# Context products in fp32 with 512 moving weight columns, and two of seven row-sum additions on DVE

## The edit

- The context keys and values are multiplied in fp32, with the normalised context stationary and 512 columns of the unsplit weights moving. Keys come out by token and are transposed by TensorE; the high and low parts of the context and of its weights fall away.
- One half of the context values is multiplied ahead of the key transposes and one behind the layer norm's transposes; three filler products (keep_warm) there are removed.
- The context and first feed-forward weights are loaded inside the head loop, the others at other points, at other addresses.
- The splits of the output, cross-query and first feed-forward weights stand in the last two head pairs; those of the second output weights move from GpSimd to DVE, ahead of the new rows.
- In each of the first seven pairs two of the seven additions (keys steps 1 and 7) move from GpSimd to DVE.
- The last pair's sums are multiplied before the output product, and the layer-norm statistics of a row tile follow its new rows directly.
- GpSimd rotates the context keys before it adds the bias, and the last split of ScalarE (w2) stands ahead of the cross-attention loop.

Addresses, signals and small reorderings are left out below.

```diff
+DVE_ADDS = (1, 7)
...
+                if t == 0:
+                    sp.dma_start(m.wkc[:], io["w_ctx_k"]).then_inc(s.wkc_in.sem, 16)
+                if t == 1:
+                    sp.dma_start(m.wvc[:], io["w_ctx_v"]).then_inc(s.wvc_in.sem, 16)
+                if t == 2:
+                    sp.dma_start(m.w1_raw[:], by_rows("ff_w1", KD)).then_inc(s.w1.loaded.sem, 16)
...
+            pv(HP - 1, KT - 1)
+            pe.wait_ge(*s.sum_read.at(HP - 2))
+            sum_rows(HP - 1)
             pe.wait_ge(*s.wo.lo.at(0))
             pe.wait_ge(*s.o_lo.at(HP - 3))
-            pv(HP - 1, KT - 1)
-            output(0, (0,), range(HP - 2))
-            pe.wait_ge(*s.sum_read.at(HP - 2))
-            sum_rows(HP - 1)
-            output(0, (1, 2, 3), range(HP - 2))
-            pe.wait_ge(*s.o_lo.at(HP - 2))
-            output(0, range(QT), (HP - 2,))
+            output(0, range(QT), range(HP - 2))
             pe.wait_ge(*s.o_lo.at(HP - 1))
-            output(0, range(QT), (HP - 1,))
-            parts = [(a, b, k) for k in range(2) for a, b in split_products(m.wkc_hi, m.wkc_lo, m.c_hi, m.c_lo)]
-            pe.wait_ge(*s.wkc.lo.at(0))
-            pe.wait_ge(*s.c_low.at(0))
+            output(0, range(QT), (HP - 2, HP - 1))
+
+            def context_product(n, half, weights):
+                for k in range(2):
+                    mm = nc.tensor.matmul(bank(n), m.c_y[0:KW[k], k], weights[0:KW[k], k, half * HALF:(half + 1) * HALF],
+                                          start=(k == 0), stop=(k == 1))
+                return mm
+
+            def context_values(half):
+                context_product(6 + half, half, m.wvc).then_inc(s.cv_mm.sem, 1)
+
+            pe.wait_ge(*s.wkc_in.at(0))
+            for half in range(2):
+                mm = context_product(2 + half, half, m.wkc)
+            mm.then_inc(s.ck_mm.sem, 1)
+            pe.wait_ge(*s.wvc_in.at(0))
+            pe.wait_ge(*s.o_read.at(HP - 1))
+            context_values(0)
+            pe.wait_ge(*s.ck_rows.at(0))
             for h in range(HP):
-                for i, (w, x, k) in enumerate(parts):
-                    mm = nc.tensor.matmul(bank(2)[:, h * M:(h + 1) * M], w[0:KW[k], k, h * P:(h + 1) * P], x[0:KW[k], k, 0:M],
-                                          start=(i == 0), stop=(i == len(parts) - 1))
-            mm.then_inc(s.ck_mm.sem, 1)
+                mm = nc.tensor.transpose(bank(2)[:, h * M:(h + 1) * M], m.c_kt[0:M, h * P:(h + 1) * P], m.ident[0:M, 0:M])
+            mm.then_inc(s.ck_turned.sem, 1)
             turn(2)
-            keep_warm(KEEP_WARM[0])
...
+            context_values(1)
...
+                    if t == HP - 1 and step == 0:
+                        low(s.wo, m.wo_lo, m.wo_raw, m.wo_hi)
+                    if t == HP - 1 and step or 0 <= t < HP - 1 and step in DVE_ADDS:
+                        add(t, step)
                     if t == HP - 1 and step == 3:
-                        low(s.wkc, m.wkc_lo, m.wkc_raw, m.wkc_hi)
+                        low(s.cq, m.cq_lo, m.cq_raw, m.cq_hi)
                     if t == HP - 1 and step == 6:
-                        low(s.wo, m.wo_lo, m.wo_raw, m.wo_hi)
-            divide(HP - 2)
-            low_outputs(HP - 2)
+                        low(s.w1, m.w1_lo, m.w1_raw, m.w1_hi)
             dve.wait_ge(*s.sum_mm.at(HP - 1))
             nc.vector.reciprocal(m.last_divisor[:], bank(WORK)).then_inc(s.recip.sem, 1)
+            divide(HP - 2)
             divide(HP - 1)
+            low_outputs(HP - 2)
             low_outputs(HP - 1)
-            low(s.cq, m.cq_lo, m.cq_raw, m.cq_hi)
+            low(s.wo2, m.wo2_lo, m.wo2_raw, m.wo2_hi)
...
-            low(s.w1, m.w1_lo, m.w1_raw, m.w1_hi)
             dve.wait_ge(*s.ck_swap.at(0))
...
-                    if 0 <= t < HP - 1 and step:
+                    if 0 <= t < HP - 1 and step and step not in DVE_ADDS:
                         add(t, step)
...
-            pool.wait_ge(*s.add.at(HP - 1))
-            low(s.wvc, m.wvc_lo, m.wvc_raw, m.wvc_hi)
             power(2)
+            pool.wait_ge(*s.ck_swap.at(0))
+            tensor(m.c_z_sw[:], m.c_z_sw[:], m.c_sin[:].unsqueeze(1).to_broadcast([P, HP, M]), ALU.mult).then_inc(s.ck_sin.sem, 1)
             pool.wait_ge(*s.ln_xn.at(2))
             pool.wait_ge(*s.late_bias_in.at(0))
+            pool.wait_ge(*s.ck_rope.at(0))
             tensor(m.x[:], m.x[:], rows(m.bo2), ALU.add).then_inc(s.x_bias.sem, 1)
-            pool.wait_ge(*s.ck_swap.at(0))
-            tensor(m.c_z_sw[:], m.c_z_sw[:], m.c_sin[:].unsqueeze(1).to_broadcast([P, HP, M]), ALU.mult).then_inc(s.ck_sin.sem, 1)
-            low(s.wo2, m.wo2_lo, m.wo2_raw, m.wo2_hi)
```

More of the change, by code:

```diff
@@ L107, in __init__ @@
         self.c_y = small("ctx_y", [2, P])
-        self.c_hi, self.c_lo = small("ctx_hi", [2, P], F32R), small("ctx_lo", [2, P], F32R)
         self.s_max, self.s_sum = ([small(f"{n}{u}", [QT, 2]) for u in range(2)] for n in ("cross_max", "cross_sum"))
@@ L133, in __init__ @@
         self.o_hi, self.o_lo = at("o_hi", 175, [HP, HALF], F32R), at("o_lo", 191, [HP, HALF], F32R)
[L135 to L138, removed]
+        self.wkc, self.wvc, self.wo_raw = at("wkc_sb", 69, [KD, MID]), at("wvc_sb", 77, [KD, MID]), at("wo_raw", 12, [HP, D])
+        self.c_kt = at("ctx_keys_by_token", 171, [MID])
+        self.wo_hi, self.wo_lo = at("wo_hi", 4, [HP, D], F32R), at("wo_lo", 12, [HP, D], F32R)
         self.bo2, self.b2 = at("cross_bias", 47, [D]), at("ff2_bias", 48, [D])
@@ L145, in __init__ @@
         self.c_z, self.c_z_sw = at("ctx_z", 105, [HP, M]), at("ctx_z_swap", 107, [HP, M])
[L146 to L150, removed]
+        self.cq_raw = at("cq_raw", 39, [KD, MID])
+        self.cq_hi, self.cq_lo = at("cq_hi", 51, [KD, MID], F32R), at("cq_lo", 39, [KD, MID], F32R)
+        self.cz = [at(f"cross_z{u}", kb, [HALF]) for u, kb in enumerate((149, 151, 69, 71))]
+        self.cz_sw = [at(f"cross_z_swap{u}", kb, [HALF]) for u, kb in enumerate((153, 155, 73, 75))]
+        self.cq = [at(f"cross_q{u}", kb, [HALF]) for u, kb in enumerate((157, 159, 161, 163, 77, 79, 81))]
         self.cp = [at(f"cross_probs{u}", 165 + 2 * u, [QT, 2, M]) for u in range(P_BUFS)]
         self.cp_t = [at(f"cross_probs_turned{u}", 101 + 2 * u, [HALF]) for u in range(2)]
-        self.wo2_raw, self.wo2_hi, self.wo2_lo = at("wo2_raw", 69, [HP, D]), at("wo2_hi", 77, [HP, D], F32R), at("wo2_lo", 69, [HP, D], F32R)
-        self.w1_raw, self.w1_hi, self.w1_lo = at("w1_raw", 109, [KD, F]), at("w1_hi", 59, [KD, F], F32R), at("w1_lo", 109, [KD, F], F32R)
-        self.w2_raw, self.w2_hi, self.w2_lo = at("w2_raw", 133, [TILES, D]), at("w2_hi", 39, [TILES, D], F32R), at("w2_lo", 133, [TILES, D], F32R)
+        self.wo2_raw, self.wo2_hi, self.wo2_lo = at("wo2_raw", 117, [HP, D]), at("wo2_hi", 125, [HP, D], F32R), at("wo2_lo", 117, [HP, D], F32R)
+        self.w1_raw, self.w1_hi, self.w1_lo = at("w1_raw", 85, [KD, F]), at("w1_hi", 59, [KD, F], F32R), at("w1_lo", 85, [KD, F], F32R)
+        self.w2_raw, self.w2_hi, self.w2_lo = at("w2_raw", 133, [TILES, D]), at("w2_hi", 109, [TILES, D], F32R), at("w2_lo", 133, [TILES, D], F32R)
         self.hidden = at("hidden", 149, [4, HALF])
@@ L193, in __init__ @@
                                                                        ("stat", "mom", "var", "rstd", "xn"))
-        self.c_turned, self.c_mod, self.c_low = c("ctx_turned", 2), c("ctx_mod", 4), c("ctx_low", 2)
+        self.c_turned, self.c_mod = c("ctx_turned", 2), c("ctx_mod", 2)
         self.ln_stat, self.ln_mom, self.ln_xn = c("ln_stat", QT), c("ln_mom", QT), c("ln_xn", QT)
@@ L216, in __init__ @@
         weight = lambda n: WeightSignals(dma(n + "_in"), c(n + "_hi_done"), c(n + "_lo_done"))
-        self.wkc, self.wvc, self.wo, self.cq = weight("wkc"), weight("wvc"), weight("wo"), weight("cq")
+        self.wo, self.cq = weight("wo"), weight("cq")
+        self.wkc_in, self.wvc_in = dma("wkc_in"), dma("wvc_in")
         self.wo2, self.w1, self.w2 = weight("wo2"), weight("w1"), weight("w2")
-        self.ck_mm, self.ck_read, self.ck_swap = c("ctx_k_mm"), c("ctx_k_read"), dma("ctx_swap", 2)
+        self.ck_mm, self.ck_rows, self.ck_turned = c("ctx_k_mm"), c("ctx_k_rows"), c("ctx_k_turned")
+        self.ck_read, self.ck_swap = c("ctx_k_read"), dma("ctx_swap", 2)
         self.ck_sin, self.ck_cos, self.ck_rope = c("ctx_sin_done"), c("ctx_cos_done"), c("ctx_rope", 2)
@@ L277, in build @@
     diagonal = lambda tile, h: tile[HEADS[h], :, h * DH:(h + 1) * DH]
-    ctx_v_ps = lambda h: (bank(3)[HEADS[h]], bank(6)[HEADS[h]])
+    ctx_v_ps = lambda h: (bank(6)[HEADS[h]], bank(7)[HEADS[h]])
     with nc.Block() as block:
@@ L349, in _ @@
                         sp.dma_start(m.divisor[HEADS[h]], inv_d[h].partition_broadcast(DH)).then_inc(s.inv_in.sem, 16)
+                if t == HP - 3:
+                    sp.wait_ge(*s.proj.at(HP - 1))
```

(100 more changed lines are left out.)

## The computation

```python
D, H, DH = 256, 16, 64          # model width, heads, head width; MID = H * DH = 1024
attn_in = _adaln(x, cond, ln1_w, ln1_b, g1_w, g1_b, b1_w, b1_b)
x = _attn(attn_in, attn_in, sa_wq, sa_wkv, sa_wo, sa_bo) + x
cross_in = _adaln(x, cond, ln1_w, ln1_b, g1_w, g1_b, b1_w, b1_b)
ctx_n = _ln(context, ca_lnc_w, ca_lnc_b)
x = _attn(cross_in, ctx_n, ca_wq, ca_wkv, ca_wo, ca_bo) + x
ffn_in = _adaln(x, cond, ln2_w, ln2_b, g2_w, g2_b, b2_w, b2_b)
h = jax.nn.gelu(ffn_in @ ff_w1 + ff_b1, approximate=False)
x = h @ ff_w2 + ff_b2 + x
# _attn: k, v = split(ctx @ wkv); q, k = rope(q), rope(k); softmax(q k^T / 8) v; then @ wo + bo
```

## The kernel as it stood

| | before |
| --- | --- |
| median of 3 runs | 399.22 us (398.9 to 430.42) |
| profiled execution | 402.38 us, span of its slowest core 400.6 us |
| PE busy | 362.3 us (90%) |
| DVE busy | 273.1 us (68%) |
| GpSimd (POOL) busy | 210.7 us (53%) |
| ScalarE (ACT) busy | 173.7 us (43%) |
| chain that ended last | PE 68%, DVE 22%, issue 5%, POOL 2%, DMA 2% |
| PE idle ahead of the scans (L449) behind DVE's row maxima | 11.8 us |

### Its profile

The page is one execution under the profiler, slowest core; times in us unless marked ns, Lnnn a source line. Parts: engine busy times, 40 slices in busy tenths (PEclk is TensorE's granted clock), DMA queues, the critical chain, the costliest instruction groups (busy, mean ns, idle before and its releaser), DMA issues.

```text
span 400.6 us, 4594 instructions; the slowest of 8 cores (391.3 to 400.6 us)
## 1 busy us (share of the span) xinstructions
PE 362.3 (90%) x1694; PEld 206.9 (52%) x1694; DVE 273.1 (68%) x321; ACT 173.7 (43%) x230; POOL 210.7 (53%) x102
## 2 busy tenths in 40 slices
PE   0999969999989789979979979999999799999996
PEld 0768645334334234224324323332798577778796
DVE  3666592784876986875884876649985999725422
ACT  1356415454454434534534444467424234352541
POOL 1023152799886945965875886821513649617000
PEclk9999987999999989989989989999996878888888
DMA  6932110110121010110101107052741211000001
GB/s 174 273 115 80 54 51 29 52 26 28 53 79 54 1 53 35 46 51 30 55 5 50 53 7 231 1 178 82 206 137 43 92 54 54 2 0 0 2 0 52
DMA packets 17345, 25.91 MB, mean 65 GB/s; under 512 B 4638, under 2 KB 10910, under 8 KB 16940
## 3 DMA queue, kind: packets, MB, share of 16 engines
q1 hardware_dynamic: 17324, 25.64, 19.8%
HBM read 16.40 MB, written 0.58 MB: 42 GB/s over the span
## 4 chain that ended last, share of the span: by engine, by line
PE 68%; DVE 22%; issue 5%; POOL 2%; DMA 2%; ACT 1%; SPq 0%; DVEq 0%; ACTq 0%
PE banks L479 10%; PE banks L465 10%; PE banks L434 9%; PE banks L523 6%; DVE maxima L1012 5%; DVE turned L908 5%; PE banks L418 5%; PE banks L449 5%; PE banks L463 4%; PE banks L688 3%; PE banks L698 3%; DVE wqk_lo L908 3%; PE banks L585 2%; PE banks L487 2%; DMA gate_weights<-in_gate_w 2%
## 5 line engine op out<-in xcount | busy, mean ns | idle before, releaser
L1205 POOL TENSOR_TENSOR sums<-sums,probs 128x1024 f32<-128x1024 f32 x42 | 111.1, 2646 | 26.2 <-ACT probs L782 23.7
L1012 DVE TENSOR_REDUCE maxima<-banks 128x2 f32<-128x1024 f32 x64 | 78.0, 1222 | 61.6 <-PE banks L449 61.6
L782 ACT ACTIVATE probs<-banks 128x1024 f32<-128x1024 f32 x64 | 65.6, 1024 | 71.4 <-PE banks L465 70.1
L479 PE MATMUL banks<-probs,values 128*64 128x512 f32 x256 | 71.4, 637 | 1.3 <-DVE wo_lo L908 1.3
L465 PE MATMUL banks<-turned 64*128 64x512 f32 x256 | 68.3, 612 | 0.0
L449 PE MATMUL banks<-k_hi,q_hi 64*128 64x512 f32 x128 | 36.0, 563 | 11.8 <-DVE maxima L1012 11.8
L1205 POOL TENSOR_TENSOR z_swap<-z_swap,sin 128x512 f32<-128x512 f32 (+1 forms) x16 | 30.7, 1916 | 21.4 <-DMA z_swap<-z 21.4
L449 PEld LDWEIGHTS banks<-k_hi,q_hi 64*128 64x128 f32 x128 | 12.0, 186 | 50.3 <-DVE maxima L1012 41.7
L479 PEld LDWEIGHTS banks<-probs,values 128*64 128x64 f32 x256 | 12.9, 138 | 46.9 <-issue 38.2
L1205 POOL TENSOR_TENSOR sums<-probs,probs 128x1024 f32<-128x1024 f32 x7 | 16.7, 2385 | 30.9 <-ACT probs L782 30.9
L908 DVE TENSOR_TENSOR turned<-z_swap,z 128x512 f32<-128x512 f32 (+1 forms) x16 | 31.0, 1934 | 0.0
(11 more groups left out here) (153 smaller groups left out, 683.9 us busy)
## 6 DMA issues: line engine op xcount, KB each, us to landing
z_swap<-z SPq DMA_DIRECT2D x16, 256.0 KB, 2.3
wqk_raw<-in_w_qk SPq DMA_DIRECT2D x8, 256.0 KB, 2.7
z_swap<-z SPq DMA_DIRECT2D x16, 128.0 KB, 2.0
w_raw<-in_ff_w SPq DMA_DIRECT2D x2, 1024.0 KB, 9.2
cross_z_swap<-cross_z SPq DMA_DIRECT2D x16, 128.0 KB, 2.1
divisor<-inv_d SPq DMA_DIRECT2D x14, 128.0 KB, 2.9
gate_weights<-in_gate_w SPq DMA_DIRECT2D x4, 256.0 KB, 6.6
wv_raw<-in_w_v SPq DMA_DIRECT2D x2, 512.0 KB, 7.3
```

The costliest lines, as they stand in the source:

```text
L479: mm = nc.tensor.matmul(bank(O_BANK)[HEADS[h]], m.v[:, kt, dims], m.probs[(p * KT + kt) % PROBS][:, h], start=(kt == 0), stop=(kt == KT - 1))
L782: nc.scalar.activation(m.probs[n % PROBS][:].rearrange("p h n -> p (h n)"), banks[:, 2 * (kt % 2):2 * (kt % 2) + 2].rearrange("p h n -> p ...
L1012: nc.vector.tensor_reduce(m.maxima[:, :, qt, half:half + 1], banks[:, scan_banks(p, n):scan_banks(p, n) + 2], AX.X, ALU.max) \
L1205: tensor = lambda out_, a, b, op: nc.gpsimd.tensor_tensor(out_, a, b, op)
```

## Measured

Faster: a run takes 2.5% less time than it did.

The changed kernel takes 388.84 us (median of 4 runs, 387.88 to 389.62), the kernel before 399.22 us (398.90 to 399.82): a ratio of 0.9745, 95% interval 0.9718 to 0.9771, so about 10.4 us faster.

The account below looks back on a forecast made before the run. Between self-attention's output product and the cross-attention loop, the chain was taken to run over TensorE, then DVE. Saving 8 us there and 2 us from the loop's additions gave 399.2 - 8 - 2 = 389 us, range 382 to 397 us.

Parts of the forecast that it names:

- 8 us from the stretch between the output product of self-attention and the cross-attention loop: Self-attention's output product to cross-attention loop: TensorE's earlier transposes and DVE's shorter chain save 8 us in all.
- 2 us from the two additions per pair on DVE: Self-attention loop: GpSimd gives 14 of 49 additions to DVE, into expected gaps; DVE's own operations shorten; 2 us back.
- TensorE reaching the layer norm's transposes some 2 us earlier: TensorE before cross-attention: wide fp32 products replace 48 narrow key products, half behind the transposes, which start some 2 us earlier.
- half of the new products: Context products on TensorE: half of their estimated work falls after the layer norm's transposes.
- upper estimate for the fp32 products: Context keys and values on TensorE: eight full fp32 products of 512 moving columns estimated at 4 to 8 us.
- 1.2 us for the key transposes: TensorE, beside the eight wide context products: transposes estimated at about 1.2 us.
- Some 6 us from the split and the context keys on DVE: DVE before cross-attention: w_lo split (2.28 us) moved into last head pair, keys 5.66 to about 1.4 us; some 6 us.
- 2.8 us on each: Context keys on DVE beside GpSimd's work: read as 2.8 us each, against 0.69 us uncontended.
- The way to 408 us: Self-attention loop: 14 additions delay the row maxima, costing 17 us on the chain; 408 us; chance of slower 0.06.

## Afterwards

### Why the prediction came out right, and where its steps did not

The prediction was 389 us, in 382 to 397 us: 8 us from the stretch between the output product of self-attention and the cross-attention loop, 2 us from the two additions per pair on DVE. 388.84 us were measured.

The main cause of the 10.4 us is the stretch from the first context product to the first cross score, which fell from 25.1 to 18.0 us; in it two chains were shortened, and either alone gave only a part. One is TensorE's: while the narrow key products of before ran, the granted clock fell from 1.00 to 0.50. With narrow fp32 keys of 64 moving columns put into the changed kernel, it took 395.69 us, 6.9 us more; with 128 columns and the same weight loads the clock stayed at 1.00 and it took 390.58 us. So roughly 5 of these us go with the clock and 2 with the products' length. The other chain is DVE's: with the splits of two later weights put back at their places the changed kernel took 395.62 us, 6.8 us more; a part of this is that GpSimd's bias addition, which the change puts behind the context keys, then ran beside DVE's rotations (2.83 us for one, 0.68 us alone). With both put back it took 398.16 us, 9.3 us more. In the kernel before, leaving the two splits out gave 4.4 us. How much of the shared part belongs to one or the other has no answer of its own, since each chain hides some of the other.

Point by point:

- TensorE reaching the layer norm's transposes some 2 us earlier: right in size (9.1 to 6.7 us from the first context product), incomplete in its reason. The prediction counted products and columns; it did not look at the granted clock of that stretch, 0.50 in a part of it. What it called half of the new products, behind those transposes, is a quarter in the change, two of eight. Its upper estimate for the fp32 products, 8 us, was the right one (6.13 + 1.93 us on the chain); its 1.2 us for the key transposes were 0.49 us.
- Some 6 us from the split and the context keys on DVE, 8 us for the whole stretch: the mechanism is shown (keys 5.66 to 1.41 us, the first of them waiting for GpSimd's 5.02 us). The wait fell on one addition alone, 4.94 us beside 0.69 us, and not 2.8 us on each, as the prediction read it from their sum. The 8 us were called less than the full sum, but they are the plain sum of its 2 and 6 us; the stretch gave 7.1 us, of which 0.8 us were lost again ahead of it.
- 2 us from the additions: this step failed. With all additions on GpSimd again the kernel took 388.73 us, against 388.84 us. TensorE's wait behind the row maxima was 11.8 us with them on GpSimd and 12.1 us with them on DVE: the moved work fell into idle time of DVE, and the time that GpSimd was relieved of had not ended any wait.
- Not counted: the last value product freed of the split of the output weights (1.2 us), the shorter way from the last output product to the feed-forward (8.0 to 7.0 us, put down to the layer-norm statistics that follow each row tile), a somewhat shorter cross-attention loop (27.4 to 26.6 us, as in the kernel before without the two splits), and against them the new wait of ScalarE for the second output weights (0.8 us net). No run tests the first, the second or the last alone, nor the three filler products that were removed, which stood on the chain of before for 1.28 us. Together these terms stand where the 2 us of the additions had been put, so that the sum came out closer than its steps: that is luck.
- The way to 408 us, 14 additions delaying the row maxima, did not occur: the loop did not get longer.

### What to carry to other kernels

A row of narrow products should be read by its granted clock and not only by its busy share: here the kernel took 395.69 us with 64 moving columns, 390.58 us with merely twice the columns, and 388.84 us with the operands swapped so that the wide side moves. Work that stands on a chain costs more than its length where another engine's instruction has to wait for it, as the addition of 0.69 us did that took 4.94 us beside GpSimd's split; moving it under an earlier stage gains both. Where two chains end close to each other, the gains of shortening each do not add up, and each has to be tested with the other as it was and as it is.

### What the runs showed of the hardware

- The clock fell without a pause in the products: 0.50 in stretches with TensorE busy 2.00 of 2.00 us by its records and 64 moving columns per weight load, 1.00 with 128 columns. Sixteen fp32 products took 6.47 us with 128 columns and 7.31 us, in part at 0.50, with 64.
- It fell in the idle gap as well: with the splits put back, TensorE was idle from 311 to about 320 us, the clock fell in that gap, and 0.50 held on past 322 us, into the first cross scores.
- With 64 columns the runs lie further apart (393.03 to 397.64 us) than with all wide products (387.88 to 389.62 us). That the half clock does this is not shown: the kernel before has it in all 8 cores, and its runs lie within 398.56 to 400.58 us.
- Eight fp32 products of 512 moving columns took 8.06 us at the full clock, about 1.0 us each.
